# Splitting the two small transfers of each head group's maxima over two queues, in a new order of steps

## The chip, the cores and the metric

The kernel runs on the 8 cores of one Trainium2 chip, one program on all of them with different data; no core talks to another. The metric is the device time of the slowest core in microseconds (us).

## The reference, cut to what matters

Four layers run one after another over `x` of 4 x 512 x 128. Layers 0 and 3 have self attention with 16 heads of width 8, cross attention over 77 context tokens and an MLP; layer 1 is a retrieval layer with three routed experts and a gate; layer 2 is cross attention alone. Layer 0's self attention has rotary embeddings and a mask of 512 x 512:

```python
def _attn(q, k, v, mask):
    s = jnp.einsum('bqhd,bkhd->bhqk', q, k) * scale
    s = jnp.where(mask, s, jnp.finfo(s.dtype).min)
    a = jax.nn.softmax(s, axis=-1)
    return jnp.einsum('bhqk,bkhd->bqhd', a, v)
# every layer: x = x + gate * (attention(norm(x)) @ W_out), then cross attention, then the MLP
```

## The kernel before, in words

A core takes one batch row and one half of its 512 tokens as the tokens that it returns. It works on all 512 in two lanes of 256, lane 0 the half that it returns, lane 1 the other, whose result is needed only as keys and values of the last self attention. So both lanes go through layers 0, 1 and 2, and from the last self attention (named 3) on lane 0 is alone.

Self attention (`a` is 0 or 3) needs the maximum of every row of scores ahead of the exponential. Queries and keys are split into three bfloat16 parts each and stacked on partitions (`qs`, `ks`), by transfers within the on-chip memory that `stack_planes` issues (steps `planes` on SyncE, `planes_pool` on GpSimd). The 16 heads make four head groups `hg`. For each group:

- `max`: TensorE computes scores (line 1189) into a pair of PSUM banks, VectorE takes the maximum with the mask (line 947, layer 0) or without (line 950, layer 3); four such steps a group.
- `max_parts`: GpSimd splits the maxima into three bfloat16 parts (lines 566 to 569).
- `max_t`: TensorE transposes them (line 1196), VectorE copies them to `mrow` (line 954).
- `max_rows`: SyncE waits for that copy and issues two transfers of 3 KB each, one for each half `e` of the partitions, which put the maxima into spare rows of `qs` (line 479). Both add to one semaphore, `mrows[s][hg]`.
- `exp`: TensorE computes the transposed scores less the maxima (lines 1214 and 1219 in layer 0, 1226 in layer 3), ScalarE the exponential (line 696); four steps a group. The first of a group waits for 32 counts on the semaphore.
- `pv`: TensorE multiplies by the values (line 1241); two steps a group.

The whole program is one list of steps, `PLAN`, written out by hand as strings: `MERGE` gives the order in which 14 chains of steps are merged, `BANK_OF` the PSUM bank of each step, `FILL_OF` how many dummy matmuls on a matrix of ones (line 1420) TensorE runs ahead of a step. Each engine runs its own steps in the order of `PLAN` and waits on counts of other engines. A step's kind says which engines it has, in `STEPS`. ScalarE also issues the loads of the weights (`load`, line 608), in its place in the order; `setup_m` and `late_w` are such loads of two parts of 320 KB each. `mods` are products with one column which turn the conditioning into scales and gates, `ctx_stats`, `ctx_norm`, `ctx_t`, `ctx_k`, `ctx_v` and `ctx_blocks` prepare the 77 context tokens.

Of the kernel before, what the change touches and what calls it, by code (L numbers as in the profile page):

```python
# [32 lines left out]
LANES = 2  # L33
LT = T // LANES
TB, LB = T // P, LT // P
# [3 lines left out]
HG = 4  # L39
# [6 lines left out]
PLANES = 8  # L46
LOW, TOP = 6, 7
HALF = P // 2
# [8 lines left out]
SELF, CROSS = (0, 3), (1, 2, 4)  # L57
# [3 lines left out]
UNIT = 2 * 2 * LB  # L61
# [35 lines left out]
    "ln_stats": ("dve",), "ln_rstd": ("pool",), "ln_norm": ("dve",), "ln_t": ("pe", "act"),  # L97
    "rope": ("pe", "dve"), "proj": ("pe", "act"), "v": ("pe", "act"),
    "part1": ("act",), "part2": ("dve",), "part3": ("dve",), "planes": ("sp",),
    "max": ("pe", "dve"), "max_parts": ("pool",), "max_t": ("pe", "dve"), "max_rows": ("sp",),  # L100
    "exp": ("pe", "act"), "pv": ("pe",), "pv_out": ("act",),
    "heads_t": ("pe", "dve"), "attn_t": ("pe", "act"), "attn_out": ("pe", "dve"), "bias": ("pool",),
    "l1_scores": ("pe", "dve"), "l1_exp": ("act",), "l1_probs": ("dve",), "l1_probs_t": ("pe", "act"),
# [85 lines left out]
def open_marks(streams, n):  # L189

    while streams[n] and streams[n][0][0] in ("core", "cross"):
        what, (s, a) = streams[n].popleft()
        rows, max_, exp, pv = (streams[NCHAIN + 4 * s + i] for i in range(4))
        if what == "cross":
            max_ += [(s, "x_max", a, t, c) for t in range(LB) for c in range(2)]
            rows += [(s, "x_mt", a, t) for t in range(LB)]
            exp += [(s, kind, a, t) for t in range(LB) for kind in ("x_st", "x_exp")]
            pv += [(s, "x_pv", a, t) for t in range(LB)] + [(s, "x_out", a, 0)]
            continue
        max_ += [(s, "max", a, hg, p) for hg in range(HG) for p in range(2 * LB)]  # L200
        rows += [(s, kind, a, hg) for hg in range(HG) for kind in ("max_parts", "max_t", "max_rows")]
        exp += [(s, "exp", a, hg, p) for hg in range(HG) for p in range(TB)]
        for hg in range(HG):
            pv += [(s, "pv", a, hg, n_) for n_ in range(TB // 2)]
            pv += [(s, "pv_out", a, hg // 2)] if hg % 2 else []
# [24 lines left out]
def fills(step):  # L230
# [12 lines left out]


MERGE = (
    "bafbbaaccffcabadaabcaabaaabbffbababeaaabccbabdcdbefabbhbhhhgehhghhghbffhiggihhhigighiijgfhghijiljlgfglijjiglkililiilkjlk"
    "ilkjifljklmjjlkmlkmlmmkafmlnkamlmaakmnakkmmdmnnanacdmmmnndmndannddbhhbhhgbigiiifbbcbjbjfjballfalflakfmkmamaamannnabbabba"
    "baabaabcacbababbbabdaabccbababacaabcbaaabaabbaabaabbaaabbaabbbbabababhhhhbgbgidibbbiibjjjbballclalkamkcammmanaannbabaaaa"
    "abababababbaabcabbabbhbhhhhghghghghhgihigihgihhighjihgigijigijigjiiiiijjjjjjaaaaaaaaahhhhiggiiijjjaaaaaaaaaaaaaa")

BANK_OF = (
    "012301203040264026402624026402062456026205620246024064502620462024602645204562056502650264012141024060234004540124060234"
    "004501210201203012012013012012012013012013012012302304260123404501246021041045012012012402604260426042604264026304604260"
    "4604620101020460454010101020")

FILL_OF = (
    "00020000j040000060000030000000000000000000000000000000000000000000000000000000000000000000000000000000000000000000000000"
    "00000010000000000000000030000210000000010003000000000001000000000000000000000001000000001000000000000000202107200d000000"
    "6000060000000010000000000000002000000013192200000100000231920102")

def plan():

# [39 lines left out]
def build(nc, io, out):  # L302
    ctx = ExitStack()
    with ctx:
        def sb(name, shape, dt=F32):
            return ctx.enter_context(nc.sbuf_tensor(name, shape, dt))
# [4 lines left out]
        def sem(name):  # L311
            return ctx.enter_context(nc.semaphore(name))

        def per(name, shape, dt=F32):

            return [sb(f"{name}{s}", shape, dt) for s in range(LANES)]
# [11 lines left out]
        for load, table in TABLES:  # L328
            n = sum(n for _, n in table)
# [32 lines left out]
        rows = sb("rows", [P, NROW, D]); rt_row = sb("rt_row", [P, E])  # L362
# [24 lines left out]
        qs = {0: per("qs", [P, G, LT], BF16), 3: [sb("qs3", [P, G, LT], BF16)]}  # L387
        mx = per("mx", [P, HG, UNIT]); mr = per("mr", [P, HG, UNIT]); mp = per("mp", [P, HG, MAXCOLS], BF16)
        mrow = per("mrow", [3 * UNIT, HG, P], BF16)
# [21 lines left out]
        pe_done, act_done, dve_done, pool_done = (done[e] for e in ENGINES[:4])  # L411
# [1 line left out]
        qread = [[sem(f"q_stacked{s}_{n}") for n in range(2)] for s in range(LANES)]  # L413
        kread = [[sem(f"k_stacked{s}_{n}") for n in range(2)] for s in range(LANES)]
        loaded_rows = sem("loaded_rows")
        mrows = [[sem(f"max_rows{s}_{u_}") for u_ in range(HG)] for s in range(LANES)]

        def link(eng, s, count, ins):

# [4 lines left out]
        def count(engine, step):  # L424

            return ORDER[engine][step]
# [15 lines left out]
        def stack_planes(engine, s, a, w, part):  # L442

            for c in (Q_PLANES, K_PLANES)[w][part]:
                rows_ = slice(c, P, PLANES)
                to = qs[a][s][rows_, :, :] if w == 0 else ks[a][rows_, :, LT * s:LT * (s + 1)]
                engine.dma_start(to, qp[w][s][:, part, :]).then_inc((qread if w == 0 else kread)[s][part % 2], 16)  # L447

        with nc.Block(no_gpsimd_drain=True) as block:
            @block.sync  # L450
            def _(sp):
# [21 lines left out]

                def max_rows(k, s, a, u_):
                    sp.wait_ge(dve_done, count("dve", (s, "max_t", a, u_)))
                    side = 3 * UNIT // 2
                    for e in range(2):
                        top = HALF * e + TOP
                        sp.dma_start(qs[a][s][top:top + 2 * PLANES + 1:PLANES, 2 * u_:2 * u_ + 2, :].rearrange("r g (t n) -> r (g t) n", t=LB),
                                     mrow[s][side * e:side * (e + 1), u_, :]).then_inc(mrows[s][u_], 16)  # L480

                def store(k, s):
                    sp.wait_ge(dve_done, count("dve", (s, "mlp_add", 1)))
# [15 lines left out]
            def _(pool):  # L499
                n = [0]  # L500
# [18 lines left out]
                def planes_pool(k, s, a, w, part):  # L519
                    pool.wait_ge(dve_done, count("dve", (s, "part2", a, w)))  # L520
                    if a == 0:
                        pool.wait_ge(set_planes, 2)
                    elif w == 1:
                        pool.wait_ge(pool_done, count("pool", (0, "values_clear")))
                    stack_planes(pool, s, a, w, part)

                def values_clear(k, s):
                    pool.wait_ge(pe_done, count("pe", (0, "mods", 2)))
                    pool.wait_ge(pe_done, count("pe", (0, "e2_bias")))
                    pool.memset(ks[3][:, :, :].rearrange("p g n -> p (g n)").bitcast(F32), PAIR_OF_MINUS_ONES)  # L530
                    clear_values(va[3]).then_inc(pool_done, 1)
# [512 lines left out]
            def _(pe):  # L1044
# [153 lines left out]
                def exp(k, s, a, hg, p):  # L1198
# [3 lines left out]
                        pe.wait_ge(act_done, count("act", (0, "mask_k")))  # L1202
                        pe.wait_ge(mask_swapped, 32)
                    if p == 0:
                        pe.wait_ge(mrows[s][hg], 32 * (SELF.index(a) + 1))
                    free_bank(k)
                    b = wide(k)
                    g, kbs = 2 * hg + p % 2, (2 * (p // 2), 2 * (p // 2) + 1)
                    if a == 0:

                        for e, c in ((0, 0), (1, 1), (0, 1), (1, 0)):
                            r, o = HALF * e, HALF * c
# [3 lines left out]
                        for i, kb in enumerate(kbs):  # L1216
                            for e, c in ((0, 0), (1, 1), (0, 1), (1, 0)):
                                r, o = HALF * e, HALF * c
# [4 lines left out]
                    for i, kb in enumerate(kbs):  # L1223
                        for e in range(2):
                            r = HALF * e
# [271 lines left out]
```

## Time and profile before

| what | value |
|---|---|
| median of the runs before | 272.22 us (271.98, 272.22, 287.22) |
| the profiled execution, its own time | 270.69 us |
| its span, core 1, first to last instruction | 268.9 us |
| TensorE busy in the span | 227.4 us (85%) |
| VectorE, ScalarE, GpSimd busy | 145.4, 126.0, 54.8 us |
| dummy matmuls at line 1420 | 258 records, 38.0 us busy |

The profile is of one execution, on its slowest core. A time in it is measured from the span's start. What an engine waited for stands in brackets behind a row, as the idle time just before the row and the instruction that ended it. An engine's queue is marked with a q where the row is the issuing of a transfer: SPq is SyncE's, ACTq ScalarE's; GpSimd's transfers are shown as rows of POOL. A dummy matmul, like every float32 matmul, is two records.

### The profile page before, as it was taken

How to read it: one execution, taken by the hardware profiler on the slowest of the kernel's cores; microseconds unless marked ns; L12 is line 12 of the kernel's file. 1: busy time of each engine (PE TensorE's matmuls, PEld its weight loads, DVE VectorE, ACT ScalarE, POOL GpSimd, SP SyncE). 2: the span in 40 equal slices, each digit the busy share in tenths (PEclk: the TensorE clock that was granted, in tenths of full speed). 3: DMA queues.
4: the chain of work that ended last, by engine and by line, in shares of the span. 5: the costliest groups of instructions: out<-in, count | busy, mean ns of one | idle time of the engine just before them, and what ended most of it. 6: DMA issues, size and time to landing. Idle time of an engine off the chain costs nothing. (4 is left out here: it accounts for less than half of the span.)

```text
span 268.9 us, 6857 instructions; the slowest of 8 cores (264.4 to 268.9 us)
## 1 busy us (share of the span) xinstructions
PE 228.1 (85%) x2751; PEld 163.8 (61%) x2751; DVE 145.3 (54%) x446; ACT 125.6 (47%) x186; POOL 54.8 (20%) x125
## 2 busy tenths in 40 slices
PE   6695668999999999988998999999876579978774
PEld 6595433434466677677787877767673334567573
DVE  5696997999861261623353265553637990125120
ACT  2144027585884434266668475536220189512432
POOL 4639111111150110011212234331240111020010
PEclk9599597999997996899999999999999999999999
DMA  6758430401100003510000000000240000000000
GB/s 130 206 149 211 129 98 2 131 12 50 49 3 2 0 2 77 166 39 0 2 0 0 4 0 0 5 1 5 69 128 11 1 4 1 2 0 2 2 0 20
DMA packets 11205, 11.53 MB, mean 43 GB/s; under 512 B 2123, under 2 KB 8344, under 8 KB 11176
## 3 DMA queue, kind: packets, MB, share of 16 engines
q10 hardware_dynamic: 3168, 6.13, 8.0%
q1 hardware_dynamic: 7464, 3.86, 5.9%
q0 software_dynamic: 544, 1.12, 1.5%
q8 instruction: 22, 0.36, 0.6%
q14 instruction: 7, 0.06, 0.1%
HBM read 7.16 MB, written 0.13 MB: 27 GB/s over the span
## 5 line engine op out<-in xcount | busy, mean ns | idle before, releaser
L696 ACT ACTIVATE pr<-bank 128x1024 f32<-128x1024 f32 x48 | 46.5, 1024 | 25.9 <-PE bank L1219 14.3
L947 DVE CUSTOM_DVE_ANT_0 bank<-bank,mask_q 128x512 f32<-128x512 f32 x64 | 42.1, 720 | 4.7 <-PE bank L1189 4.6
L1420 PE MATMUL bank<-ones 128*128 128x128 f32 x258 | 38.0, 289 | 2.1 <-DVE mx L950 1.4
L1420 PEld LDWEIGHTS bank<-ones 128*128 128x128 f32 x258 | 34.5, 201 | 5.3 <-DVE mx L950 2.1
L557 POOL TENSOR_TENSOR rstd<-var,eps_pow 128x2 f32<-128x2 f32 x14 | 9.8, 702 | 101.7 <-DVE var L904 101.7
L1189 PE MATMUL bank<-ks,qs 64*128 64x512 bf16 x96 | 18.0, 412 | 8.6 <-DMA qs<-qp 2.1
L1241 PE MATMUL bank<-pr,va 128*32 128x256 f32 x384 | 25.1, 389 | 0.0
L972 DVE RECIPROCAL rec<-bank 128x32 f32<-128x32 f32 x8 | 2.8, 355 | 39.6 <-PE bank L1306 39.6
L950 DVE TENSOR_REDUCE mx<-bank 128x2 f32<-128x1024 f32 x16 | 18.4, 1208 | 3.9 <-PE bank L1189 3.9
L675 ACT ACTIVATE xt<-bank,affine 128x256 f32<-128x256 f32 x14 | 7.8, 562 | 21.8 <-PE bank L1145 21.8
L707 ACT ACTIVATE pr<-bank 77x2048 f32<-77x2048 f32 x6 | 11.0, 1871 | 13.9 <-PE bank L1283 13.8
L961 DVE TENSOR_REDUCE xmp<-bank 128x8 f32<-128x616 f32 x20 | 14.7, 792 | 4.4 <-PE bank L1253 4.3
L1241 PEld LDWEIGHTS bank<-pr,va 128*32 128x32 f32 x384 | 10.6, 111 | 9.5 <-issue 4.3
L1214 PE MATMUL bank<-mask_k,identb 64*64 64x512 bf16 x64 | 13.9, 430 | 2.4 <-DMA qs<-mrow 1.8
L1189 PEld LDWEIGHTS bank<-ks,qs 64*128 64x128 bf16 x96 | 4.3, 95 | 18.3 <-DVE mx L947 4.9
L1296 PE MATMUL bank<-pr,vac 77*32 77x128 f32 x320 | 12.5, 304 | 2.4 <-ACT pr L707 2.4
L566 POOL CAST mp<-mx 128x8 bf16<-128x8 f32 x12 | 2.3, 189 | 59.5 <-DVE mx L947 40.9
L911 DVE TENSOR_SCALAR xn<-x,mv,rstd 128x128 f32<-128x128 f32 x28 | 10.3, 447 | 6.9 <-POOL rstd L557 6.7
L1214 PE MATMUL bank<-mask_x,identb 64*64 64x512 bf16 x64 | 13.9, 432 | 0.0
L1219 PE MATMUL bank<-qs,ks 64*64 64x256 bf16 x256 | 13.9, 292 | 0.0
L980 DVE TENSOR_TENSOR x<-x,bank 128x256 f32<-128x256 f32 x11 | 4.6, 418 | 16.4 <-PE bank L1412 10.2
L1296 PEld LDWEIGHTS bank<-pr,vac 77*32 77x32 f32 x320 | 9.3, 121 | 4.7 <-ACT pr L707 3.8
(240 smaller groups left out, 434.6 us busy)
## 6 DMA issues: line engine op xcount, KB each, us to landing
held_last_w<-last_w ACTq DMA_DIRECT2D x4, 358.0 KB, 3.4
ks<-qp SPq DMA_DIRECT2D x20, 64.0 KB, 2.5
qs<-qp SPq DMA_DIRECT2D x12, 64.0 KB, 2.4
held_late_w<-late_w ACTq DMA_DIRECT2D x2, 320.0 KB, 3.7
va<-setup_m ACTq DMA_DIRECT2D x2, 320.0 KB, 3.3
ks<-setup_o ACTq DMA_DIRECT2D x2, 298.5 KB, 2.8
qs<-qp POOLq DMA_DIRECT2D x9, 64.0 KB, 2.3
held_rest_w<-rest_w ACTq DMA_DIRECT2D x2, 277.0 KB, 5.6
```

The lines of the kernel that those rows point to most:

```text
L696: act.activation(pr[:, at:at + 2, :], wide(k), ACT.Exp, scale=SCALE).then_inc(act_done, 1)
L707: act.activation(pr[0:NK, at:at + XC, :], b, ACT.Exp, scale=SCALE, **kw).then_inc(act_done, 1)
L911: ins = dve.tensor_scalar(xn[s][:, t, :], x[s][:, t, :], mv[s][:, t, 0:1], rstd[s][:, t:t + 1], ALU.subtract, ALU.mult)
L947: ins = dve.tensor_tensor_reduce(b[:, e, :], b[:, e, :], mask_q[:, LB * s + qb, :], 1.0, -3e38, ALU.add, ALU.max, dst[:, e, g, qb:qb + 1])
L950: dve.tensor_reduce(dst[:, :, g, qb], b[:, :, :], AX.X, ALU.max).then_inc(dve_done, 1)
L961: dve.tensor_reduce(m, wide(k)[:, :, 0:XC * NK].rearrange("p b (h n) -> p b h n", h=XC), AX.X, ALU.max).then_inc(dve_done, 1)
L1189: ins = pe.matmul(b[:, e, :], qs[a][s][r:r + HALF, g, qb * P:(qb + 1) * P], ks[a][r:r + HALF, g, :], start=True, stop=True)
L1214: pe.matmul(b[o:o + HALF, e, :].rearrange("p (t n) -> p t n", t=2), identb[r:r + HALF, r:r + HALF], src[r:r + HALF, kbs[0]:kbs[0] + 2, LT ...
L1219: ins = pe.matmul(b[o:o + HALF, e, i * LT:(i + 1) * LT], ks[a][r:r + HALF, g, kb * P + o:kb * P + o + HALF], qs[a][s][r:r + HALF, g, :], s ...
L1241: ins = pe.matmul(b[32 * j:32 * j + 32, 0:LT], va[a][:, 2 * n + i, hg // 2, j, par:par + 32], pr[:, at + j, i * LT:(i + 1) * LT], start=fi ...
L1296: ins = pe.matmul(b[32 * j:32 * j + 32, o:o + P], vac[0:NK, CL[a], ab, j, 16 * par:16 * par + 32], pr[0:NK, at + 2 * ab + par, j * P:(j + ...
L1420: pe.matmul(dummy[:, 0:P], ones[:, :], ones[:, :], start=True, stop=True)
```

## The change

SyncE's step `max_rows` issues the transfer of `e = 0` alone. A new step `max_rows_b` on GpSimd's queue waits for the same copy and issues that of `e = 1`. Each half has a semaphore of its own, and TensorE waits for 16 counts on both. `MERGE`, `BANK_OF` and `FILL_OF` are new: 484 steps where there were 472 (12 more of `max_rows_b`), and the steps stand in another order. Of the order this is what the text below speaks of:

- the loads of the second part of `late_w` and the first of `setup_m` stand behind `v` of lane 0 and ahead of `mask_k` on ScalarE, and the second part of `setup_m` right behind `mask_k`; before, the first two stood behind `v` of lane 1, and the third behind the second `exp` of head group 1;
- `v` of lane 1 (layer 0) comes ahead of the fourth `max` on TensorE, and was behind the ninth;
- `ctx_stats` comes ahead of the first `max` on VectorE and `ctx_norm` ahead of the first `max_parts` on GpSimd; `mods` 2, `ctx_t`, `ctx_k` and `ctx_v` stand among the `max` and `exp` steps of lane 1 (layer 0), and were near or behind their end;
- in both self attentions most `exp` steps come a step or two earlier against `max` and `pv`, and `pv` later; the first `exp` of all comes ahead of the tenth `max`, and was behind it;
- `values_clear` on GpSimd comes ahead of `ln_rstd` 4 of lane 1, and `ctx_blocks` 2 in the last self attention, ahead of the third group's `max_rows_b`;
- `e2_t` and `e2_out` come about ten steps earlier.

```diff
-    "max": ("pe", "dve"), "max_parts": ("pool",), "max_t": ("pe", "dve"), "max_rows": ("sp",),
+    "max": ("pe", "dve"), "max_parts": ("pool",), "max_t": ("pe", "dve"), "max_rows": ("sp",), "max_rows_b": ("poolq",),
...
-        rows += [(s, kind, a, hg) for hg in range(HG) for kind in ("max_parts", "max_t", "max_rows")]
+        rows += [(s, kind, a, hg) for hg in range(HG) for kind in ("max_parts", "max_t", "max_rows", "max_rows_b")]
...
-        mrows = [[sem(f"max_rows{s}_{u_}") for u_ in range(HG)] for s in range(LANES)]
+        mrows = [[[sem(f"max_rows{s}_{u_}_{e}") for e in range(2)] for u_ in range(HG)] for s in range(LANES)]
...
+        def rows_of_max(engine, s, a, u_, e):
+
+            side, top = 3 * UNIT // 2, HALF * e + TOP
+            engine.dma_start(qs[a][s][top:top + 2 * PLANES + 1:PLANES, 2 * u_:2 * u_ + 2, :].rearrange("r g (t n) -> r (g t) n", t=LB),
+                             mrow[s][side * e:side * (e + 1), u_, :]).then_inc(mrows[s][u_][e], 16)
...
                 def max_rows(k, s, a, u_):
                     sp.wait_ge(dve_done, count("dve", (s, "max_t", a, u_)))
-                    side = 3 * UNIT // 2
-                    for e in range(2):
-                        top = HALF * e + TOP
-                        sp.dma_start(qs[a][s][top:top + 2 * PLANES + 1:PLANES, 2 * u_:2 * u_ + 2, :].rearrange("r g (t n) -> r (g t) n", t=LB),
-                                     mrow[s][side * e:side * (e + 1), u_, :]).then_inc(mrows[s][u_], 16)
+                    rows_of_max(sp, s, a, u_, 0)
...
+                def max_rows_b(k, s, a, u_):
+                    pool.wait_ge(dve_done, count("dve", (s, "max_t", a, u_)))
+                    rows_of_max(pool, s, a, u_, 1)
...
                     if p == 0:
-                        pe.wait_ge(mrows[s][hg], 32 * (SELF.index(a) + 1))
+                        for e in range(2):
+                            pe.wait_ge(mrows[s][hg][e], 16 * (SELF.index(a) + 1))
```

The three strings are replaced in full; the digits of `FILL_OF` add up to 129 before and 140 after.

## Rows read from the trace of the kernel before

**Rows 1.** The page: busy time of each engine, and the group of the dummy matmuls
```profile
PE 227.4 (85%) x2751; PEld 163.6 (61%) x2751; DVE 145.4 (54%) x446; ACT 126.0 (47%) x186; POOL 54.8 (20%) x125
...
L1420 PE MATMUL bank<-ones 128*128 128x128 f32 x258 | 38.0, 289 | 2.3 <-DVE mx L950 1.4
```

**Rows 2.** Busy time by stage, core 1: stretch, its length, then each engine
```profile
28.00:40.00 12.00, 10.08 (x47) 5.55 (x51) 11.30 (x36) 1.15 (x3) 1.30 (x7) 0.58 0.22 55
40.00:76.00 36.00, 32.79 (x504) 14.53 (x496) 33.07 (x104) 25.33 (x28) 4.31 (x23) 1.00 0.29 63
76.00:92.00 16.00, 16.00 (x248) 10.58 (x244) 5.00 (x32) 10.00 (x17) 4.37 (x9) 1.00 0.01 2
92.00:190.00 98.00, 90.87 (x1189) 73.69 (x1187) 43.03 (x142) 51.92 (x89) 18.49 (x26) 0.97 0.07 21
...
203.00:219.00 16.00, 11.03 (x87) 5.90 (x90) 15.66 (x16) 4.80 (x7) 2.34 (x12) 1.00 0.00 1
219.00:232.40 13.40, 12.31 (x180) 5.72 (x181) 3.13 (x5) 11.23 (x13) 0.78 (x4) 1.00 0.01 3
```

**Rows 3.** In order of time: head group 3 of lane 0, layer 0
```profile
53.34 1.44 SPq L479 DMA_DIRECT2D qs<-mrow  x2
...
57.81 0.40 PE L1214 MATMUL bank<-mask_k,identb 64*64 64x512 bf16 x2 [1.18 <-DMA qs<-mrow]
```

**Rows 4.** Issues of transfers: durations min/median/max in ns; landing us on the page
```profile
L479 SPq DMA_DIRECT2D qs<-mrow x24: 697/698/867, 36.7 to 224.3; - x24
...
L447 POOL DMA_DIRECT2D qs<-qp x9: 525/527/554, 19.9 to 195.6; - x9
...
qs<-qp POOLq DMA_DIRECT2D x9, 64.0 KB, 2.3
```

**Rows 5.** In order of time: the last self attention
```profile
210.37 1.54 SPq L479 DMA_DIRECT2D qs<-mrow  x2
...
212.67 0.19 POOL L566 CAST mp<-mx 128x8 bf16<-128x8 f32 x1 [3.64 <-DVE mx L950]
...
214.36 3.85 ACT L696 ACTIVATE pr<-bank 128x1024 f32<-128x1024 f32 x4 [9.87 <-PE bank L1226]
...
228.70 3.66 PE L1241 MATMUL bank<-pr,va 128*32 128x256 f32 x64
```

**Rows 6.** What the DMA moved from 210 to 214 us, in 40 slices
```profile
GB/s 0 0 0 0 0 0 0 0 0 0 0 0 0 0 0 0 0 18 13 0 0 0 0 0 0 18 13 0 0 0 0 0 0 0 0 0 0 0 0 0
```

**Rows 7.** In order of time: head group 0 of lane 0, layer 0
```profile
36.68 1.66 SPq L479 DMA_DIRECT2D qs<-mrow  x2
...
38.90 0.94 PE L1420 MATMUL bank<-ones 128*128 128x128 f32 x6 [0.27 <-ACT va L643]
...
39.77 0.40 PE L1214 MATMUL bank<-mask_k,identb 64*64 64x512 bf16 x2
...
40.59 1.02 ACT L696 ACTIVATE pr<-bank 128x1024 f32<-128x1024 f32 x1
```

**Rows 8.** In order of time, TensorE: two of the steps that are moved
```profile
80.78 2.29 PE L1067 MATMUL bank<-cond,va 128*128 128x1 f32 x20
...
88.20 1.12 PE L1131 MATMUL bank<-cxt,held_rest_w 128*128 128x77 f32 x8
```

**Rows 9.** Ahead of the first maximum: SyncE's queue, TensorE, and a stretch
```profile
24.16 3.11 SPq L447 DMA_DIRECT2D qs<-qp  x5
...
28.04 1.89 PE L1189 MATMUL bank<-ks,qs 64*128 64x512 bf16 x8 [3.20 <-DMA qs<-qp]
...
24.00:28.00 4.00, 0.84 (x8) 0.65 (x6) 1.57 (x4) 0.45 (x2) 2.60 (x5) 0.98 0.74 185
```

**Rows 10.** The same stretch on core 1, then on core 2; the granted clock is third-last
```profile
102.90:109.80 6.90, 6.90 (x67) 4.36 (x58) 0.95 (x4) 1.55 (x3) 0.00 (x0) 0.51 0.38 106
...
102.90:109.80 6.90, 6.71 (x98) 4.48 (x88) 4.35 (x9) 1.52 (x4) 0.00 (x0) 1.00 0.69 205
```

**Rows 11.** The view of the cores: span and mean granted TensorE clock
```profile
core 2: 264.4 us, clock 0.955
```

More of the change, by code:

```diff
@@ L245 @@
 MERGE = (
[L246 to L249, printed above, removed]
+    "fafbafabbcdcabccabafaafaabbabeacbdaaaabcbabdafdbabfbcbfbhebhfhbhdhhggeghhghihggihhighigihihggjgfihjilgcliigjfglligjgjili"
+    "liklkjiljklidlkjmljkkjkfkmlmdkmllmdmklnalkmkmnkammmkkknmnanammnaammfnandnfnabhfhbhhgbigbiibbijbcjjballallkamkammmaacnann"
+    "bfabafbaaabccbbabacbaababbbabaabababbabaabccbabaaaabaabaabbdbaaababbabbababbahhhbgbbicihbbgbibbciljljkmjmllakmamaananana"
+    "bacaaaababbaaababbaabbbabbabhhbhhhhggghghhighghgihihgiihgdgihhiggijigigjgigijiijiijjjjjjaaaaaaaaahhhhiggiiijjjaaaaaaaaaa"
+    "aaaa")
 BANK_OF = (
-    "012301203040264026402624026402062456026205620246024064502620462024602645204562056502650264012141024060234004540124060234"
-    "004501210201203012012013012012012013012013012012302304260123404501246021041045012012012402604260426042604264026304604260"
-    "4604620101020460454010101020")
+    "012301230460246042604206420642602467204260426402426042670420640245024602460742360430643034602411204260234004560124062014"
+    "004567012010210310230120120120132103102107670102312304267016050446470464504450120310201204642064206240624604206420640250"
+    "6206250101020460454010101020")
 FILL_OF = (
-    "00020000j040000060000030000000000000000000000000000000000000000000000000000000000000000000000000000000000000000000000000"
-    "00000010000000000000000030000210000000010003000000000001000000000000000000000001000000001000000000000000202107200d000000"
-    "6000060000000010000000000000002000000013192200000100000231920102")
+    "000200000ba0000006000601000000100000000000000000000000000000000000000000000000000000000000000000000000000000000000000000"
+    "00000010000000000000000201000000000100000107000000000001000000000000000000000000031000000000000000000001000020720e000000"
+    "6000601000000101000000001000010000000023292200000100000232920102")
 def plan():
```

## The prediction

> **What bounds the kernel now.** I read the page first, then the stages, then what TensorE waited for. TensorE is busy 85% of the span, and 38.0 of its 227.4 us are dummy matmuls [rows 1]; no other engine is above 54%. So it is either full, or held up by a chain, and the stages say which. From 28 to 40 us VectorE is the full one (11.3 of 12): it takes the first maxima, and TensorE has no `exp` to do yet. From 40 to 76 both are nearly full (TensorE 32.8 of 36, so 3.2 us idle; VectorE 33.1). From 76 to 92 TensorE has no idle time at all, and from 92 to 190 it has 7.1 us in 98. In the last self attention VectorE is full until 219 (15.7 of 16), then TensorE until 232.4 (12.3 of 13.4) [rows 2]. Behind that is one chain of lane 0 alone, whose steps the change leaves in their order. The transfers of the maxima are waited for visibly in one place, for 1.18 us [rows 3].
>
> **The split of the two transfers.** SyncE needs 0.70 us to issue one [rows 4], so the second of a pair starts that much later; the bytes show it too: a pair issued from 210.37 on [rows 5] gives two bursts of small traffic, at about 211.7 and 212.5, each 1.4 us after its issue began [rows 6]. With two queues both issues begin together. GpSimd's issue takes 0.53 us, and its transfers of 64 KB land in 2.3 us [rows 4]. No row has a small transfer of GpSimd's, so I bound its burst from both sides: not before its issue is over (0.5 us after it began), and not later than those 2.3 us. SyncE's own half now sets an end 0.7 us earlier than before; GpSimd's may be 0.2 us later than the second was (2.3 against 0.7 + 1.4). I take 0.5 us earlier, as GpSimd's landings are so near to SyncE's bursts that the half on SyncE should be the last or nearly so. This is earlier for each of 12 groups, but counts only where TensorE waits for it.
>
> The Trainium skill, page "DMA: Bandwidth & Descriptors", section "Latency and other measured facts", speaks against the split: a transfer of GpSimd's gets its first byte after about 1 us, one of SyncE's after about 0.6. By that the half on GpSimd would be the last, and the pair would be ready 0.7 - 0.4 = 0.3 us earlier instead of 0.5. No row here has the start of a small one of GpSimd's.
>
> The new wait on GpSimd is for the copy to `mrow`. Behind it in its queue stands the next group's `max_parts`. That step begins at 212.67, 2.3 us after the copy that the issue at 210.37 followed, as it waits for VectorE's maxima [rows 5]; so GpSimd is free for the issue, and the cost is nothing. The cover is VectorE's maxima; without it, each issue would cost 0.53 us. SyncE has one issue less to make.
>
> **The first `exp`.** The copy is done at 36.7, the pair issued by 38.3. TensorE first waits for `v` of lane 1 (ScalarE), runs three dummies, and starts `exp` at 39.77; ScalarE loads its table until 40.59, when its first exponential starts [rows 7]. After the change `v` of lane 1 is long done, so the table can be loaded early, and the `exp` stands ahead of the tenth `max`. Left are the landing (36.7 + 1.4 and a few tenths, near 38.5) and six dummies (0.29 us each at the mean, 38.0/129, so 1.7), which can run while the transfer flies. I take `exp` ahead of 39.3 and ScalarE's start at 39.6: 1.0 us gained. Bounds: nothing, if VectorE's pace sets the stage anyway, and 1.9 us, if it starts at landing.
>
> **The gap at 56.6.** The `exp` of group 3 waits 1.18 us for maxima issued from 53.34 on [rows 3]: landing took over 4 us, amid weight loads. In the new order `mods` 2 and other steps stand ahead of this `exp`, and the pair is 0.5 us earlier, so the gap goes. I take 1.2 us; bounds 0 and 2.2, which leaves one of the 3.2 us that TensorE is idle from 40 to 76 [rows 2].
>
> **The steps moved.** `mods` 2 is 2.3 us of TensorE; `ctx_k` and `ctx_v` are eight matmuls and 1.1 us each [rows 8]. They leave the full stretch from 76 to 92 for one in which TensorE has 3.2 us idle. Moving work between two stretches of a full engine gives nothing: only filled idle time counts, and that is the term above. On VectorE they are a part of its 5.0 us from 76 to 92, 2 us by estimate, and go into a stretch with 2.9 us free (36 - 33.1) [rows 2], so it is nearly full too. `ctx_stats` and `ctx_norm` go where VectorE has 2.4 us free of 4 [rows 9]. `values_clear` stands ahead of a `ln_rstd` of lane 1, in a hole of several us of GpSimd's (busy 18.5 of 98) [rows 2], and `ctx_blocks` 2 ahead of a `max_rows_b` that waits for VectorE anyway: nothing for either. Dummies: eleven more; most stand where TensorE waits. Two fall among the first `exp` steps, 0.6 us at most: I take 0.2 (0 to 0.6). Between 92 and 190 the order of both lanes is shuffled with nothing that the rows price; the 7.1 us idle bound a gain, and a lane held up bounds a loss: I take 0, from -1.5 to +1.5.
>
> **The loads ahead of the last queries.** The first `max` waits 3.2 us for a transfer of queries that SyncE issues at 24.16, and lands after 3.8 us, while the DMA is busy at 0.74 and moves 185 GB/s [rows 9]. The new order puts two, then three loads of 320 KB just there. Bounds: 0.3 us gained (SyncE's order brings lane 1's keys forward), and 3.5 us lost, if the 640 KB go first at those 185 GB/s. The pieces are on different queues and should share; a quarter of the DMA's time is free. I take 0.4 lost, with 2.0 as the end of the forecast's own range, the rest being a rival.
>
> **The last self attention.** The first `exp` lets ScalarE start at 214.36, after 9.87 us of waiting [rows 5]; TensorE ran dummies and a `max_t` ahead of it, though its maxima landed near 212.7 [rows 6]. It now stands ahead of both, so ScalarE starts 1 to 1.5 us earlier. But from 219 on TensorE is the full one: eight `pv`, eleven `exp`. The last four `pv` take 3.66 us from 228.70 [rows 5], and the new order puts `pv` later, so the early start is mostly given back. I take 0.3 gained; bounds 0.9 gained (the idle 1.1 less a rest) and 0.7 lost.
>
> **The sum.** +0.4 - 1.0 - 1.2 + 0.2 + 0 - 0.3 = -1.9 us on the span of 268.9, so 267.0. The profiled execution took 270.69, 1.8 more than its span, and would take 268.8; the median of the runs is 1.5 above that: 272.22 - 1.9 = 270.3.
>
> **The rivals.**
> - *TensorE is full anyway* (272.2). What is won early is waited away at VectorE's maxima. For it: VectorE's 33.1 of 36 with 2 us more work; against: the 1.18 us at which both stood.
> - *A stretch at half clock goes or comes* (266.9). Core 1 is at 0.51 of full clock, that is at 1.2 GHz, for 6.9 us from 102.9, TensorE full throughout; core 2 is at 1.00 there [rows 10], and is the core with the shortest span, 264.4 [rows 11]. Half of 6.9 is 3.4 us. The one-column products near there are moved. -1.9 - 3.4 = -5.3. Against: such products still stand near the same `pv`.
> - *The loads go first* (273.4, the slower side). With 3.5 us in place of 0.4, the sum is +1.2. The place is the first `max`; it turns the sum from a gain to a loss once the first `max` is over 2.3 us later. For it: the 3.8 us of landing already.
> - *The split doesn't shorten anything* (271.4). GpSimd's half lands 0.2 us later than the second did, and all of the first `exp` and half of the gap's term is lost: -1.9 + 0.5 + 0.6 = -0.8 us.
>
> **How the numbers follow.** Chances: my sum 0.47, full anyway 0.18, the clock 0.12, the loads first 0.13, no shorter 0.10. The measurement tells about 2% from no change, which is 5.4 us. The sum's own bounds reach from about 268 to 272.5. The range holds these, the loads and most of the clock's case: 266.9 to 273.6. Faster by over 2% (under 266.8) is half of the clock's case and a little of luck in the middle stretch: 0.09. Slower by over 2% (over 277.7) needs the loads and a lane held up: 0.05.
>
> **What would show it.** Right: two issues that begin together at each group; the first exponential near 39.6; no wait for `mrow` in the 50s; 76 to 92 shorter by what moved out, and the last `pv` ending within 0.7 us of its place against the first maximum of that stage. Wrong: the first `max` over 2 us later; GpSimd's half landing last by more than 0.5 us; VectorE waiting among lane 1's maxima, behind `mods` 2; another clock between 80 and 110.

## The result and the profile after

The changed kernel took 274.53 us (median of 20 runs), the kernel before 272.52 us beside it (20 runs). In some executions of either kernel the cores of one die are slower at a lower granted clock, and ratios and means here are over the others. The ratio is 1.0057, 95% interval 1.0032 to 1.0082: slower by about 1.6 us, where 1.9 us of gain was forecast. The profiled execution took 277.23 us, 2.7 us above its kernel's median, with spans of 267.3 to 273.5 us over the cores. Sizes are therefore taken from the means of all eight cores, and from a second record of the same kernel (273.96 us, in the experiments).

The page (this one shows core 6, with core 1 one of the two slowest), the rows that answer to [rows 1] and the landings of [rows 4]: line, engine, operation and count, then busy us and mean ns or, for issues, KB and median us to landing.

```profile
PE 236.4 (86%) x2773; PEld 169.3 (62%) x2773; DVE 145.9 (53%) x446; ACT 126.4 (46%) x186; POOL 62.0 (23%) x137
...
L1428 PE MATMUL bank<-ones 128*128 128x128 f32 x280 | 41.8, 291 | 1.2 <-DVE mx L954 0.6
...
qs<-qp SPq DMA_DIRECT2D x12, 64.0 KB, 5.2
```

The first two rows look like a fuller TensorE and are no more than a longer span with 22 more records of dummies. The third is the finding: SyncE's transfers of queries take 5.2 us to land, where the page of before had 2.4:

```profile
qs<-qp SPq DMA_DIRECT2D x12, 64.0 KB, 2.4
```

In order of time on core 1, answering to [rows 9], with the loads on ScalarE's queue and the first masked maximum of VectorE:

```profile
22.85 0.34 ACTq L615 DMA_DIRECT2D held_late_w<-late_w  x1
...
23.22 0.46 ACTq L615 DMA_DIRECT2D va<-setup_m  x1
...
23.79 0.37 ACTq L615 DMA_DIRECT2D va<-setup_m  x1
23.90 3.85 SPq L448 DMA_DIRECT2D qs<-qp  x5
...
33.53 1.46 PE L1196 MATMUL bank<-ks,qs 64*128 64x512 bf16 x6 [9.23 <-DMA qs<-qp]
34.18 0.70 DVE L954 CUSTOM_DVE_ANT_0 bank<-bank,mask_q 128x512 f32<-128x512 f32 x1 [7.50 <-PE bank L1196]
```

SyncE issues the last five planes at 23.90, even a little earlier than before (24.16). But three loads of 320 KB were issued just ahead of them, and TensorE waits 9.23 us where it waited 3.20 (5.5 to 9.2 us over the eight cores, before 1.7 to 3.3). The same stretches by the clock and the DMA (last three columns: granted clock, DMA share, GB/s):

```profile
24.00:28.00 4.00, 0.30 (x3) 0.11 (x1) 2.61 (x8) 1.78 (x1) 2.28 (x5) 1.00 0.88 225
28.00:31.00 3.00, 0.00 (x0) 0.00 (x0) 0.00 (x0) 0.00 (x0) 2.29 (x3) 0.64 1.14 263
31.00:34.00 3.00, 0.47 (x4) 0.28 (x6) 0.00 (x0) 0.00 (x0) 0.00 (x0) 0.50 1.01 153
```

For 3 us TensorE, VectorE and ScalarE do nothing at all and the DMA is full. The three loads are 960 KB; at 225 to 263 GB/s that is 3.7 to 4.3 us. Over the eight cores the first maximum starts at 31.6 us (29.4 to 34.2), where it started at 27.4 (25.4 to 28.7): 4.2 us later.

The stages that answer to the first two of [rows 2]:

```profile
28.00:40.00 12.00, 5.95 (x24) 3.29 (x25) 5.82 (x19) 1.73 (x3) 2.66 (x5) 0.53 0.56 113
40.00:76.00 36.00, 33.73 (x429) 16.77 (x432) 31.11 (x106) 18.07 (x22) 7.25 (x28) 0.92 0.11 27
```

VectorE, full in the first before (11.30), has 5.82 us of work in it now; the maxima have slid into the second, where ScalarE gets 18.07 us done instead of 25.33. TensorE's granted clock in the second is 0.92 where it was 1.00.

What was meant to be gained is there as well. Head group 0, and then group 1, on core 1 (for [rows 7] and [rows 3]):

```profile
42.16 22.23 SPq L453 DMA_DIRECT2D qs<-mrow  x4
42.44 0.67 POOL L453 DMA_DIRECT2D qs<-mrow  x1 [1.89 <-DVE mrow L961]
...
44.69 0.40 PE L1222 MATMUL bank<-mask_k,identb 64*64 64x512 bf16 x2 [0.48 <-DMA qs<-mrow]
45.37 1.02 ACT L703 ACTIVATE pr<-bank 128x1024 f32<-128x1024 f32 x1 [7.39 <-PE bank L1227]
...
47.44 0.75 SPq L453 DMA_DIRECT2D qs<-mrow  x1
...
51.22 0.40 PE L1222 MATMUL bank<-mask_k,identb 64*64 64x512 bf16 x2 [1.26 <-DMA qs<-mrow]
```

Both issues begin within 0.3 us, and the product that needs them starts 2.53 us after SyncE's. (The length of a grouped SPq row runs to the last of its transfers; its start counts.) The first exponential comes 11.2 us after the first maximum, before 12.0. But while the gap of 1.18 us at 57.81 is gone, TensorE waits 1.26 us at 51.22, for a pair that was issued from 47.44 on. Both are waits of core 1. In the kernel before no other core waits for maxima behind the first group of layer 0, in the change one other does (core 7, 0.58 us).

### The profile page after: what moved, and what is told of

Read it like the earlier page. It is cut to its first block, busy times and chain, and to the rows that moved or that the text cites. A ratio compares the mean times of both kernels' runs of the same rounds, so it can differ in the third digit from the quotient of the medians.

```text
span 273.5 us, 6904 instructions; the slowest of 8 cores (267.3 to 273.5 us)
## 1 busy us (share of the span) xinstructions
PE 236.4 (86%) x2773; PEld 169.3 (62%) x2773; DVE 145.9 (53%) x446; ACT 126.4 (46%) x186; POOL 62.0 (23%) x137
## 4 chain that ended last, share of the span: by engine, by line
PE 57%; DVE 17%; issue 10%; ACT 6%; DMA 6%; POOL 2%; SPq 1%; DVEq 0%; ACTq 0%; POOLq 0%
PE bank L1249 9%; DVE mx L957 5%; PE bank L1222 4%; PE bank L1428 3%; PE bank L1261 3%; PE bank L1196 3%; PE bank L1227 3%; DMA qs<-qp 2%; PE bank L1282 2%; PE bank L1304 2%; PE bank L1291 2%; ACT pr L714 2%; PE bank L1365 2%; PE bank L1406 2%; PE bank L1413 2%
## 5 line engine op out<-in xcount | busy, mean ns | idle before, releaser
L703 ACT ACTIVATE pr<-bank 128x1024 f32<-128x1024 f32 x48 | 47.2, 1024 | 32.1 <-PE bank L1227 21.6
L1428 PE MATMUL bank<-ones 128*128 128x128 f32 x280 | 41.8, 291 | 1.2 <-DVE mx L954 0.6
L1428 PEld LDWEIGHTS bank<-ones 128*128 128x128 f32 x280 | 37.1, 201 | 6.9 <-issue 1.7
L1196 PE MATMUL bank<-ks,qs 64*128 64x512 bf16 x96 | 19.3, 439 | 11.7 <-DMA qs<-qp 7.1
L968 DVE TENSOR_REDUCE xmp<-bank 128x8 f32<-128x616 f32 x20 | 15.0, 795 | 12.1 <-PE bank L1261 10.5
L1222 PE MATMUL bank<-mask_k,identb 64*64 64x512 bf16 x64 | 13.2, 409 | 1.0 <-DMA qs<-mrow 0.7
L453 POOL DMA_DIRECT2D qs<-mrow x12 | 7.1, 588 | 30.4 <-DVE mrow L961 30.4
L1222 PE MATMUL bank<-mask_x,identb 64*64 64x512 bf16 x64 | 13.3, 411 | 0.0
L1227 PE MATMUL bank<-qs,ks 64*64 64x256 bf16 x256 | 13.1, 278 | 0.0
L1304 PE MATMUL bank<-pr,vac 77*32 77x128 f32 x320 | 11.7, 288 | 1.5 <-ACT pr L714 1.5
L714 ACT ACTIVATE pr<-bank,cbias_c 77x2048 f32<-77x2048 f32 x4 | 7.6, 1959 | 11.4 <-PE bank L1291 11.4
```

The lines of the kernel that those rows point to most:

```text
L703: act.activation(pr[:, at:at + 2, :], wide(k), ACT.Exp, scale=SCALE).then_inc(act_done, 1)
L714: act.activation(pr[0:NK, at:at + XC, :], b, ACT.Exp, scale=SCALE, **kw).then_inc(act_done, 1)
L968: dve.tensor_reduce(m, wide(k)[:, :, 0:XC * NK].rearrange("p b (h n) -> p b h n", h=XC), AX.X, ALU.max).then_inc(dve_done, 1)
L1196: ins = pe.matmul(b[:, e, :], qs[a][s][r:r + HALF, g, qb * P:(qb + 1) * P], ks[a][r:r + HALF, g, :], start=True, stop=True)
L1222: pe.matmul(b[o:o + HALF, e, :].rearrange("p (t n) -> p t n", t=2), identb[r:r + HALF, r:r + HALF], src[r:r + HALF, kbs[0]:kbs[0] + 2, LT ...
L1227: ins = pe.matmul(b[o:o + HALF, e, i * LT:(i + 1) * LT], ks[a][r:r + HALF, g, kb * P + o:kb * P + o + HALF], qs[a][s][r:r + HALF, g, :], s ...
```

## The experiments

Each was run beside the kernel before. "First max" is VectorE's first masked maximum and "to exp" the time from it to ScalarE's first exponential, both means over the eight cores of the profiled execution. "Span" is the slowest core's span less that of before in the same runs, and "outside" the run's time less that span, both means over the runs that the ratio is of (before: 1.79 to 1.81 outside). The letters of `MERGE` name the chains; `f` is a load. Of `MERGE` only the line with the moved loads or steps is shown.

| kernel | ratio, 95% interval | first max | to exp | span | outside |
|---|---|---|---|---|---|
| before | 1 | 27.4 | 12.0 | 0 | 1.8 |
| e1_split_only | 0.998 (0.994 to 1.002) | 27.3 | 11.6 | -0.8 | 1.8 |
| e2_loads_early | 1.0054 (1.0017 to 1.0091) | 30.6 | 11.7 | +1.6 | 1.8 |
| e3_loads_back (2 runs) | none | 26.9 | 11.3 | | 2.0 |
| e4_one_queue | 1.0038 (0.9996 to 1.0081) | 30.6 | 11.7 | +0.7 | 2.0 |
| e5_loads_later | 0.9952 (0.9914 to 0.9989) | 26.4 | 11.4 | -1.8 | 2.9 |
| e6_one_load_early | 1.0022 (0.9988 to 1.0056) | 29.0 | 11.2 | +0.5 | 2.4 |
| e7_change_again | 1.0057 (1.002 to 1.0095) | 31.5 | 11.2 | +1.1 | 2.4 |
| e8_loads_back_again | 1.001 (0.9972 to 1.0047) | 27.2 | 11.2 | -0.8 | 2.5 |
| e9_split_loads_later | 0.9916 (0.9885 to 0.9947) | 25.9 | 11.9 | -2.3 | 1.8 |
| e10_one_queue_later | 0.9989 (0.9957 to 1.0021) | 26.2 | 13.1 | -0.5 | 1.8 |
| e12_values_early | 0.9974 (0.9945 to 1.0003) | 26.1 | 13.3 | -0.5 | 1.8 |
| e13_last_new | 0.9933 (0.9903 to 0.9963) | 26.5 | 12.1 | -2.1 | 1.8 |

**The split alone (e1).** The change's code, with the order, banks and dummies of before, and `max_rows_b` right behind each `max_rows`.

```diff
-    "fafbafabbcdcabccabafaafaabbabeacbdaaaabcbabdafdbabfbcbfbhebhfhbhdhhggeghhghihggihhighigihihggjgfihjilgcliigjfglligjgjili"
+    "bafbbaaccffcabadaabcaabaaabbffbababeaaabccbabdcdbefabbhbhhhgehhghhgghbffhiggihhhiggighiijgfhgghijiljlgfglijjigglkililiil"
...
```

> The order of steps of the kernel before, with only the two small transfers of a head group's maxima split over SyncE and GpSimd, a semaphore per half. No letter of the loads is moved. Theory A (the two loads that the new order puts ahead of the values of lane 1 delay the last query planes and with them the first max): the first max stays where the kernel before has it (25.4 to 28.7 us by core), the first exponential comes 11.0 to 11.4 us behind it where before had 11.8 to 13.1, and the time is 270.5 to 272.5 us, ratio 0.995 to 1.000. Rival C (the split itself costs, by GpSimd's issues or landings): ratio 1.004 or more, TensorE's waits for the transferred maxima longer than the 1.2 us of the kernel before. Rival B (the places of the later steps, the dummies or the clock): as A here, because none of them is moved.

The first max stays put and the time isn't longer: C falls, while A and B expected the same here. The first exponential gains only 0.4 us of the 0.8 expected. Core 1 shows what caps it:

```profile
33.83 6.03 SPq L453 DMA_DIRECT2D qs<-mrow  x2
...
36.04 0.45 ACTq L615 DMA_DIRECT2D va<-setup_m  x1
...
36.53 1.28 ACT L703 ACT_TABLE_LOAD   x1 [0.45 <-issue]
37.00 0.40 PE L1222 MATMUL bank<-mask_k,identb 64*64 64x512 bf16 x2
...
37.82 1.94 ACT L703 ACTIVATE pr<-bank 128x1024 f32<-128x1024 f32 x2
```

The exponential starts when ScalarE's own table load ends (36.53 + 1.28 = 37.81). It does so within 0.02 us on all eight cores here, and within 0.1 us on seven of eight in the kernel before, where core 1 has 39.30 + 1.28 = 40.58 against 40.59 [rows 7]:

```profile
39.30 1.28 ACT L696 ACT_TABLE_LOAD   x1 [0.45 <-issue]
```

In the order of before, the transfers weren't the last thing that the first exponential waited for, except on the eighth core (core 3).

**The loads alone (e2).** Before, with three letters `f` moved; two of the loads go out some 1.2 us earlier than in the change.

```diff
-    "bafbbaaccffcabadaabcaabaaabbffbababeaaabccbabdcdbefabbhbhhhgehhghhghbffhiggihhhighigiijgfhghijiljlgfglijjiglkililiilkjlk"
+    "bafbbaaccffcabadaabcaabaaabbffbababeaaabccbabdcdbefffafbbhbhhhgehhghhghbhiggihhhighigiijghghijiljlgfglijjiglkililiilkjlk"
```

> The kernel before, both halves of the maxima by SyncE, with only three load steps moved to where the change puts them: the second late weight group and the first modulation group right behind the first late weight group, ahead of the values of lane 0, the second modulation group behind these values. Theory A: TensorE waits 4 us or more for the query planes (before 1.7 to 3.3 us), the first max comes 2 to 6 us later than before, some of this is won back in the later stages, and the time is 273 to 276 us, ratio 1.004 to 1.015. Rival B or C: first max within 1 us of before, ratio 0.998 to 1.002.

This alone makes the loss: 1.0054, with the first max 3.3 us later. That is theory A; B and C expected no loss here.

**The loads back (e3, and e8 with more rounds), the change again (e7).** The change, with its three `f` where before has them.

```diff
-    "fafbafabbcdcabccabafaafaabbabeacbdaaaabcbabdafdbabfbcbfbhebhfhbhdhhggeghhghihggihhighigihihggjgfihjilgcliigjfglligjgjili"
+    "fafbafabbcdcabccabafaafaabbabeacbdaaaabcbabdafdbabbcbbhebhhbffhdhhggeghhghihggihhighigihifhggjgfihjilgcliigjfglligjgjili"
```

> The changed kernel, split maxima and all its other step places kept, with only the three load steps put back to where the kernel before has them: the second late weight group and the first modulation group behind the values of lane 1, the second modulation group behind the second exponential of head group 1. Theory A: the first max is back at 25 to 29 us, and the time is 270.5 to 272.5 us, ratio to before 0.993 to 1.000. Rival B (other places of the order, dummies, clock): first max back too, but the time stays at 273.5 to 275.5 us, ratio 1.004 to 1.010. Rival C (the split costs): as B, with waits of TensorE for the transferred maxima longer than 1.3 us.

> The kernel of e3_loads_back again, in five rounds, because only two of its four runs were to be compared (269.83 and 270.55 us). Theory A: ratio to before 0.990 to 0.997, about 270 us, 3 to 4 us under the change, so that the three load steps explain all of the change's loss and hide a gain of the rest. Rival B (the other places of the order cost as well): 0.998 or more.

> The changed kernel itself, on the same chip and beside the same runs of the kernel before as e8_loads_back_again. Expected again at 1.003 to 1.008 of the kernel before, with the first max at 29 to 34 us, whatever the theory.

The change repeats at 1.0057. Without the early loads it is at 1.001: the first max is 4.3 us earlier than in e7, TensorE waits 2.7 us for queries on core 1 instead of 5.3 (2.4 to 3.2 instead of 5.3 to 7.3 over the cores), and the mean time falls by 274.03 - 272.18 = 1.9 us. So the loads explain the loss against before. Core 1's first scores, in e7 and then in e8:

```profile
29.31 1.46 PE L1196 MATMUL bank<-ks,qs 64*128 64x512 bf16 x6 [5.33 <-DMA qs<-qp]
...
25.96 0.82 PE L1196 MATMUL bank<-ks,qs 64*128 64x512 bf16 x6 [2.74 <-DMA qs<-qp]
```

But e8 isn't at the 0.990 to 0.997 that theory A promised. Its slowest span is 0.8 us shorter than before's, and 0.7 us more lies outside the span. So rival B has a share too: what the rest of the change gains in the span is less than forecast, and the time outside takes it. The two runs of e3 (269.83 and 270.55 us) had looked better than the ten of e8.

**One load, and none (e6, e5).** From e8: one `f` forward, or the first part of `late_w` back as well.

```diff
-    "fafbafabbcdcabccabafaafaabbabeacbdaaaabcbabdafdbabbcbbhebhhbffhdhhggeghhghihggihhighigihifhggjgfihjilgcliigjfglligjgjili"
+    "fafbafabbcdcabccabafaafaabbabeacbdaaaabcbabdaffdbabbcbbhebhhbfhdhhggeghhghihggihhighigihifhggjgfihjilgcliigjfglligjgjili"
...
-    "fafbafabbcdcabccabafaafaabbabeacbdaaaabcbabdafdbabbcbbhebhhbffhdhhggeghhghihggihhighigihifhggjgfihjilgcliigjfglligjgjili"
+    "fafbafabbcdcabccabafaafaabbabeacbdaaaabcbabdadbabbcbbhebhhbfffhdhhggeghhghihggihhighigihifhggjgfihjilgcliigjfglligjgjili"
```

> The kernel of e3_loads_back with one load alone, the 320 KB of the second late weight group, put back ahead of the values of lane 0; both modulation groups stay late. Theory A, in proportion to the bytes: first max 0.7 to 2 us later than in e3_loads_back (27 to 30 us), time 0.5 to 1.5 us over it, about 271 to 272 us, ratio to before 0.995 to 1.000. Rival (a threshold: only all three loads together, 960 KB in 1 us, do harm): as e3_loads_back, within 0.3 us. Rival (this load alone does it): as the change, 273.5 us or more.

> The kernel of e3_loads_back (the change with its second late weight group and modulation groups put back), with the first late weight group moved too, from ahead of the last query planes to behind the values of lane 1, so that none of these loads of ScalarE's queue stands ahead of the query planes. Theory A (bytes of loads ahead of the last query planes delay the first max, in proportion): TensorE's wait for the query planes, 2.2 to 3.3 us with one 320 KB load ahead of them, falls by 0.5 to 1.5 us and the first max comes at 25 to 26.5 us; time 269 to 271 us, ratio to before 0.988 to 0.997. Rival (what the planes wait for is their own 64 KB transfers, not the loads): wait, first max and time as in e3_loads_back.

With no load ahead of the queries the first max is at 26.4 us, with one (e8) at 27.2, with two (e6) at 29.0, with four (e7) at 31.5. No step stands out as a threshold: 0.7, 1.9 and twice 1.2 us for each 320 KB, which at 225 to 263 GB/s take 1.2 to 1.4 us. The time follows (271.6, 272.2, 273.4, 274.0 us); e6 is 1.3 us above e8, as expected; its ratio of 1.0022 is above the expected 0.995 to 1.000 because e8's is above its own. In e5 the span is 1.8 us shorter than before's, yet 1.1 us of that is lost outside it.

**One queue in the new order (e4).** The change, both halves issued by SyncE.

```diff
                     rows_of_max(sp, s, a, u_, 0)
+                    rows_of_max(sp, s, a, u_, 1)
...
-                def max_rows_b(k, s, a, u_):
-                    pool.wait_ge(dve_done, count("dve", (s, "max_t", a, u_)))
-                    rows_of_max(pool, s, a, u_, 1)
```

> The changed kernel in its whole new order of steps, with both halves of a head group's maxima issued by SyncE one behind the other again, and nothing from GpSimd for them. Theory A: the first max stays late (29 to 34 us), the first exponential comes 11.8 to 13 us behind it where the change has 11.2, so the time is 274.5 to 276 us, ratio to before 1.006 to 1.013. Rival C (the split costs): faster than the change, ratio 0.998 to 1.003.

```profile
38.50 7.02 SPq L452 DMA_DIRECT2D qs<-mrow  x4
...
41.59 0.40 PE L1218 MATMUL bank<-mask_k,identb 64*64 64x512 bf16 x2 [1.20 <-DMA qs<-mrow]
```

Here the time of a pair can be read alone: with one queue the product starts 3.09 us after SyncE's issue (3.05 to 3.09 on all eight cores, TensorE waiting on each); with two it is 2.49 to 2.55 us in the change. The split is worth 0.5 to 0.6 us at group 0, which shows in "to exp" (11.7 against 11.2). What the DMA moved says the same. The first row is e4's core 1 from 38.50 us on, where SyncE's first issue begins; the second is the change's core 1 from 42.10 on, with issues at 42.16 and 42.44 (40 slices of 0.1 us):

```profile
GB/s 0 0 0 0 0 0 0 0 0 0 0 0 0 0 0 31 0 0 0 0 0 0 0 31 0 0 0 0 0 0 0 0 0 0 0 0 0 0 0 0
...
GB/s 0 0 0 0 0 0 0 0 0 0 0 0 0 0 0 1 35 29 0 0 0 0 0 0 0 0 0 0 0 0 0 0 0 0 0 0 0 0 0 0
```

With one queue the halves are moved 1.5 and 2.3 us after the first issue began, with two both by 1.8. In the whole time the gain doesn't show: 1.0038 and 1.0057 have intervals that overlap. The expectation of 1.006 to 1.013 was missed: by the means e4 is 0.9 us below e7 (273.1 against 274.0), 0.4 of it outside the span. So in the new order the split isn't shown to gain or to cost anything in the time.

**The combination (e9) and its half (e10).** The order of before, with only the first part of `late_w` moved back, behind `v` of lane 1; e9 has the split, e10 hasn't.

```diff
-    "bafbbaaccffcabadaabcaabaaabbffbababeaaabccbabdcdbefabbhbhhhgehhghhghbffhiggihhhighigiijgfhghijiljlgfglijjiglkililiilkjlk"
+    "bafbbaaccffcabadaabcaabaaabbffbababeaaabccbabdcdbeabbhbhhhgehhghhghbfffhiggihhhighigiijgfhghijiljlgfglijjiglkililiilkjlk"
```

> The order of the kernel before with the maxima split over SyncE and GpSimd (as e1_split_only), and the first late weight group moved from ahead of the last query planes to behind the values of lane 1. If the two effects add (loads off the planes' way about -0.6 % as e5_loads_later against e8_loads_back_again showed, the split -0.2 % as in e1_split_only), and the order of before keeps the time outside the span at 1.8 us: ratio to before 0.989 to 0.995, about 270 us, first max at 25.5 to 27 us. Rival (the gain of e5_loads_later needs the new order of steps): 0.996 to 1.000.

> The kernel before, both halves by SyncE, with only the first late weight group moved to behind the values of lane 1. Theory A: first max 0.3 to 1 us earlier than before, first exponential 11.8 to 12.2 us behind it; ratio to before 0.992 to 0.998. What is left between this and e9_split_loads_later is the split's worth: 0.3 to 0.8 us by the theory, nothing or less by the rival that the split shortens nothing.

e9 is 0.9916, about 2.3 us faster than before, and with that faster than the change. The sum of the two effects was expected at 0.989 to 0.995. e10 is no faster than before (0.992 to 0.998 was expected), though its first max is 1.2 us earlier. The two on core 1, e10 first, then e9:

```profile
32.96 6.88 SPq L479 DMA_DIRECT2D qs<-mrow  x4
34.11 0.33 ACTq L608 DMA_DIRECT2D held_late_w<-late_w  x1
...
35.43 1.28 ACT L696 ACT_TABLE_LOAD   x1 [0.93 <-issue]
37.32 0.40 PE L1214 MATMUL bank<-mask_k,identb 64*64 64x512 bf16 x2 [1.76 <-DMA qs<-mrow]
38.00 1.94 ACT L696 ACTIVATE pr<-bank 128x1024 f32<-128x1024 f32 x2 [1.28 <-PE bank L1219]
```

```profile
33.28 6.03 SPq L453 DMA_DIRECT2D qs<-mrow  x2
33.56 0.59 POOL L453 DMA_DIRECT2D qs<-mrow  x1 [1.89 <-DVE mrow L961]
34.42 0.34 ACTq L615 DMA_DIRECT2D held_late_w<-late_w  x1
...
35.75 1.28 ACT L703 ACT_TABLE_LOAD   x1 [0.93 <-issue]
35.81 0.40 PE L1222 MATMUL bank<-mask_k,identb 64*64 64x512 bf16 x2
37.04 1.96 ACT L703 ACTIVATE pr<-bank 128x1024 f32<-128x1024 f32 x2
```

With one queue the second half is issued until 32.96 + 2 x 0.70 = 34.36, and three loads start at 34.11: the product comes 4.36 us after the issue (4.4 to 4.8 on seven cores). With two queues both halves are issued by 34.15, ahead of the first load at 34.42, and it takes 2.53 (2.5 to 2.8 on seven cores). So beside bulk loads the split is worth 1.8 us to TensorE and 1.2 us to ScalarE, whose table load is the next limit (37.03, exponential at 37.04).

**The values of lane 1 early (e12).** From e9, to lift that limit: `v` of lane 1 and the loads some 12 steps earlier, banks and dummies moved with their steps (`BANK_OF` and `FILL_OF` aren't shown).

```diff
-    "bafbbaaccffcabadaabcaabaaabbffbababeaaabccbabdcdbeabbhbhhhgehhghhgghbfffhiggihhhiggighiijgfhgghijiljlgfglijjigglkililiil"
+    "bafbbaaccffcabadaabcaabaaabbffbababeaaabccbabdcdbeabbhbhhbfffhgehhghhgghhiggihhhiggighiijgfhgghijiljlgfglijjigglkililiil"
...
```

> The kernel of e9_split_loads_later with one more step moved: the values of lane 1, and right behind them the three loads and ScalarE's table load, stand behind the third maximum of head group 0 instead of behind its transfers. Theory (ScalarE's copies of these values, its load issues and its 1.28 us table load are what holds the first exponential once the transfer is split): the first exponential comes 11.0 to 11.4 us behind the first max, where e9_split_loads_later has 11.9, and the time falls by 0 to 0.8 us under it, ratio to before 0.988 to 0.992. Rival (three 320 KB loads then fly while the small transfers of the maxima do, and delay them): the first exponential 11.8 us or more behind the first max, with TensorE waiting over 0.5 us for the transferred maxima, ratio 0.992 to 0.996.

```profile
30.68 1.22 PE L1180 MATMUL bank<-held_mods_b,xt 128*128 128x128 f32 x4 [3.67 <-DVE mx L954]
...
33.37 1.28 ACT L703 ACT_TABLE_LOAD   x1 [0.93 <-issue]
...
36.58 0.85 SPq L453 DMA_DIRECT2D qs<-mrow  x1
```

Both lines of the expectation missed their cause. The table is loaded by 34.65, long ahead of need. But the moved step keeps its bank (2), which the third `max`, now right ahead of it, has just filled. TensorE waits 3.67 us until VectorE is through that maximum, with the scores of the fourth and group 0's transposition behind it in its queue, and the transfer is issued 10.0 us after core 1's first max instead of 8.0. Another bank for the step wasn't tried.

**The new order in the last self attention only (e13).** e9 up to the first `max` of that stage, the change's order, banks and dummies from there.

```diff
-    "nbabaaaaabababababbaabcabbabbhbhhhhghghgghghhgihiggihgihhighjihggigijigijiggjiiiiijjjjjjaaaaaaaaahhhhiggiiijjjaaaaaaaaaa"
+    "nbabaaaaabababababbaabcabbabbhhbhhhhggghghhighghgihihgiihggihhiggijigigjgigijiijiijjjjjjaaaaaaaaahhhhiggiiijjjaaaaaaaaaa"
...
```

> The kernel of e9_split_loads_later up to the first max of the last self attention, and from there to the end the order, banks and dummies of the changed kernel. By the prediction's term for the last self attention: 0.3 us gained (0.9 gained to 0.7 lost), so ratio to before 0.988 to 0.994 where e9_split_loads_later has 0.9916, and from the first max there to the end of the last output of the attention 28.8 us where it has 29.6. Rival (the time that lies outside the span, 1.8 us in the kernel before and 2.0 to 3.6 in the kernels with the whole new order, comes with this last part of the order): this time outside is 2.0 us or more, and the ratio 0.993 to 0.997. If the time outside stays at 1.8, it comes with an earlier part of the order.

From the first max there to the start of the last output of the attention it takes 29.0 us, where e9 takes 29.5 and before 29.2 (means over the cores). The whole time can't tell e13 from e9. The time outside stays at 1.8 us, so what adds to it doesn't come with this part of the new order alone.

## Why the prediction was wrong, point by point

In e7 the change is 1.7 us slower, 3.6 us off the forecast of 1.9 gained. Three parts make that up. The early loads cost 1.9 us where 0.4 was taken, 1.5 us more. The rest of the change shortens the slowest span by 0.8 us (e8) where 1.9 + 0.4 = 2.3 was taken, 1.5 us less. And 0.6 us more lies outside the span. No one of them alone would have taken the time out of the range.

- **The step that failed: "The loads ahead of the last queries", "I take 0.4 lost".** It measured 4.2 us at the first max and 1.9 us in the time (e7 less e8). The reason given, that "the pieces are on different queues and should share; a quarter of the DMA's time is free", was read from a stretch in which the queries already waited 3.20 us [rows 9]. What was free there was 0.26 of 4 us at 185/0.74 = 250 GB/s, or 260 KB, against 960 KB. Nor did the small pieces get ahead by sharing: on core 1 the `setup_m` loads land 7.6 us after their issue (median, below), so by 31.4 us, and TensorE gets its last plane at 33.5. The upper bound of 3.5 counted 640 KB; the third load was issued ahead of the planes as well. The rival "the loads go first" had the mechanism and its place right; it was given 0.13 and 273.4 us, where 272.22 x 1.0057 gives 273.8. That its time comes so near is in part luck: it took 3.5 us at the first `max` to cost as much in the time, where 4.2 cost 1.9, and it kept a gain of 2.3 us from the rest. So its turning point, a first `max` 2.3 us later, is wrong as well: e6, 1.7 us later than before, is at 1.0022 already, and e8, 0.2 us earlier, at 1.001. The row of the loads, in the view of core 1's transfers of the changed kernel (KB each, median us to landing):

```profile
va<-setup_m ACTq DMA_DIRECT2D x2, 320.0 KB, 7.6
```

- **The split, 0.5 us a pair: right in size** (0.5 to 0.6, e4 against the change). The reason was that the half on SyncE would be the last or nearly so; at group 0 both halves are moved within 0.3 us of each other, and GpSimd's issue starts 0.28 us after SyncE's. That it costs GpSimd nothing fits e1, whose time is no longer than before's. By the Trainium skill's first-byte times of the two queues (about 1 us for GpSimd, 0.6 for SyncE; "DMA: Bandwidth & Descriptors", section "Latency and other measured facts") the gain would have been 0.3 us, an estimate. The measured gain is larger: the bytes of both halves are moved 1.4 to 1.8 us after SyncE's issue began, which is 1.2 to 1.5 after GpSimd's.
- **The first `exp`, 1.0 us: nearly right**, 0.8 over eight cores. That ScalarE's table load set the start before and would come early in the new order was seen. What follows from it for the split wasn't said: without the new order it can give 0.4 there (e1).
- **The gap at 56.6, 1.2 us: wrong.** It was a wait of core 1 in one execution. The other seven cores didn't have it before; e1 has such waits on cores 6 and 7 (1.59 and 1.21 us), e8 on cores 2 and 3 (1.30 and 1.52), the change on core 1 at 51.22, e7 on none. So there was no 1.2 us for a new order to take from the slowest core each time; why a pair now and then takes 3.8 us and more isn't known. Over the cores e8 leads before by 1.0 us at ScalarE's table load near 119 us: no more than at the first exponential (38.3 against 39.4 us).
- **The moves from 92 to 190, nothing within 1.5: in its range, on the losing side.** e8 leads by 1.3 us at ScalarE's table load near 162 us, and by 0.1 at the first max of the last self attention (200.9 against 201.1): 1.2 us given back in a part whose order was never priced. It is so on every core: from that table load to that first max it takes 37.3 to 38.2 us before and 38.6 to 39.3 in e8. Which of its steps does that wasn't tried. Together with e8's 1.001 this is what the rival "TensorE is full anyway" expected of the time, though the gain is lost between 162 and 201 us and not at VectorE's maxima, as it said.
- **The last self attention, 0.3 us: right in size**, though at the edge of what these records tell. First max to last output is 28.8 us in each of e4 to e8 and 29.15 before, but 29.5 and 29.7 in e9 and e1, which have the order of before and the split. So there the split may cost some tenths in the old order; why wasn't looked into.
- **What the sum had no term for: the time outside the span**, taken to stay at 1.8 us. It is 2.4 us in e7 and 2.5 in the runs of the result, 0.6 to 0.7 us more.

The dummies weren't the cause: e8 has the same dummies and no clear loss. The mean granted clock is 0.950 in e7, 0.953 in the kernel before and 0.955 in e8. The clock's part isn't shown: whether the late start lowers it wasn't tried, and the 0.0042 between e7 and e8 is worth at most 0.0042 x 268 = 1.1 us of their 1.9, an estimate for a TensorE that is full throughout. It is 0.962 in e9, and I can't say how much of e9's 2.3 us is a half-clock stretch less on some cores rather than earlier data.

## What to carry to other kernels

Before you move a bulk load, look at what small transfer flies in that stretch and who waits for it; if an engine already waits for one, each load put ahead costs about its bytes over the DMA's rate, though it is on another queue (here ScalarE's against SyncE's). And before you take a wait for a gain, look for it on the other cores. A saving in one chain is worth what the next chain leaves of it: neither half of e9 gave anything that could be measured, both together 0.8%. A step moved in an order written by hand brings its bank with it.

## What the runs showed of the hardware that was not expected

- Loads on ScalarE's queue hold up transfers of 64 KB on SyncE's: the first max comes 0.7 to 1.9 us later for each 320 KB (e5, e8, e6, e7). They hold up transfers of 3 KB too: a pair whose second issue ended 0.25 us after a load's began was ready 1.8 us later than one issued ahead of the loads (e10, e9).
- GpSimd's queue is no slower here for a transfer of 3 KB: moved 1.2 to 1.5 us after its issue began, SyncE's 1.5 to 1.6 (group 0, core 1, the change and e4).
- The time outside the span is 1.74 to 1.94 us in every run behind the means of before, e1, e2, e9, e10, e12 and e13. It is 2.0 to 3.6 us in e5 to e8 (mostly near 2.1 or near 3.0), which share the new order in the early and middle part and the split, and 1.9 to 3.4 in the change's own. e4, with that order and one queue, has 1.77 to 2.03 in six of seven runs (2.98 in the other). So the split alone doesn't do it, and the new order alone does it in few runs. No row that I read shows what it is. It stays open.
